# Patch embedding of a vision tower: one matmul over two images instead of one over each

**Profiler page.** How to read it: one execution, slowest core, us unless ns; L and a number is a source line. 1 busy time by engine, 2 the same in 40 slices (tenths; PEclk the granted TensorE clock), 3 DMA queues, 4 the chain that set the end, 5 groups by cost and what they waited for, 6 DMA issues and landing times.

```text
span 3076.9 us, 57288 instructions
## 1 busy us (share of the span) xinstructions
PE 2458.1 (80%) x20869; PEld 1782.4 (58%) x20869; DVE 2099.3 (68%) x4876; ACT 1699.3 (55%) x1648; POOL 730.2 (24%) x633
## 2 busy tenths in 40 slices
PE   3678889897988888887979888979898868564776
PEld 3435656565655656564747575756566646463665
DVE  2488787777868585958686868778686866323444
ACT  0276566666656565656574756566566666121232
POOL 0012131312222121313141403132222212204333
PEclk9688989898988888888889898889898889686988
DMA  7412130303030303030302121120301000005554
GB/s 96 50 16 32 16 40 13 43 13 44 13 44 11 39 8 47 9 47 9 48 9 36 21 30 27 17 39 13 44 13 21 1 9 1 9 1 141 166 159 122
DMA packets 159189, 116.35 MB, mean 38 GB/s; under 512 B 39703, under 2 KB 149207, under 8 KB 158928
## 3 DMA queue, kind: packets, MB, share of 16 engines
q1 hardware_dynamic: 143760, 95.97, 19.8%
q0 software_dynamic: 15104, 16.57, 1.9%
q10 hardware_dynamic: 64, 0.20, 0.0%
HBM read 95.64 MB, written 17.74 MB: 37 GB/s over the span
## 4 chain that ended last, share of the span: by engine, by line
PE 53%; DVE 18%; issue 9%; ACT 6%; POOL 5%; DMA 5%; SPq 3%; DVEq 0%; POOLq 0%; ACTq 0%
PE psum L1366 10%; PE psum L1474 9%; PE psum L1457 9%; PE psum L1301 6%; DVE kbuf L780 5%; ACT trig_buf L1120 4%; POOL rstd L516 3%; DMA trig_buf<-expert_rows 3%; PE psum L1321 2%; PE psum L1488 2%; PE psum L1587 2%; DVE kbuf L788 2%; PE psum L1286 2%; DVE bn L708 2%; DMA patches<-in_x_dram 1%
## 5 line engine op out<-in xcount | busy, mean ns | idle before, releaser
L1120 ACT ACTIVATE trig_buf<-kbuf 128x2320 f32<-128x2320 int16 x512 | 1071.2, 2135 | 187.6 <-DVE kbuf L790 171.6
L1366 PE MATMUL psum<-trig_buf,trig_w 128*32 128x290 f32 x8192 | 698.4, 468 | 163.8 <-ACT trig_buf L1120 114.4
L780 DVE TENSOR_SCALAR kbuf<-x2T,lut_s,lut_b 128x580 int16<-128x580 f32 x1024 | 587.1, 635 | 49.4 <-issue 42.5
L1366 PEld LDWEIGHTS psum<-trig_buf,trig_w 128*32 128x32 f32 x8192 | 237.7, 120 | 470.6 <-ACT trig_buf L1120 191.7
L790 DVE TENSOR_SCALAR kbuf<-kbuf 128x4640 int16<-128x4640 int16 x256 | 360.9, 1410 | 9.2 <-DVE kbuf L788 0.4
L1301 PE MATMUL psum<-patches,patch_w 96*128 96x143 f32 x1024 | 262.9, 424 | 49.9 <-DMA patches<-in_x_dram 40.1
L1474 PE MATMUL psum<-qk_room,attn_room 128*73 128x145 f32 (+1 forms) x2048 | 288.4, 300 | 12.5 <-DVE qk_room L855 7.6
L513 POOL TENSOR_SCALAR ve<-mv 116x5 f32<-116x5 f32 x80 | 29.4, 368 | 1101.2 <-DVE mv L713 1101.2
L1457 PE MATMUL psum<-attn_room,qk_room 128*73 128x145 f32 (+1 forms) x2048 | 285.0, 294 | 3.0 <-POOL attn_room L564 1.8
L1474 PEld LDWEIGHTS psum<-qk_room,attn_room 128*73 128x73 f32 (+1 forms) x2048 | 266.4, 150 | 34.4 <-DVE qk_room L855 15.8
L1301 PEld LDWEIGHTS psum<-patches,patch_w 96*128 96x128 f32 x1024 | 223.7, 249 | 82.8 <-DMA patches<-in_x_dram 43.9
(11 more groups left out here) (286 smaller groups left out, 3359.2 us busy)
## 6 DMA issues: line engine op xcount, KB each, us to landing
patches<-in_x_dram SPq DMA_DIRECT2D x192, 143.0 KB, 4.4
patches<-in_x_dram SPq DMA_DIRECT2D x192, 142.3 KB, 6.0
trig_buf<-in_L_ffn_W_dram SPq DMA_DIRECT2D x88, 256.0 KB, 3.3
trig_buf<-expert_rows SPq DMA_DIRECT2D x44, 258.0 KB, 3.8
trig_buf<-in_L_ffn_b_dram SPq DMA_DIRECT2D x44, 64.0 KB, 3.4
out_dram<-attn_room,tail_ids POOLq DMA_INDIRECT x88, 4.0
expert_rows<-rows,row_index POOLq DMA_INDIRECT x80, 4.5
trig_buf<-b_cols SPq DMA_DIRECT2D x44, 2.0 KB, 3.2
```

The costliest lines, as they stand in the source:

```text
L780: i = v.tensor_scalar(kbuf[:, b, 1, j], x2T[:, :], lut_s[:, n:n + 1], lut_b[:, n:n + 1], ALU.mult, ALU.add)
L1120: a.activation(trig_buf[:, g % 2, cs], kbuf[:, g % KB, cs], ACT.Sin, bias=MINUS_PI, scale=FROM_LUT).then_inc(t_act, 1)
L1366: i = mm(acc_ps[32 * j:32 * j + 32, half, 0:HALF], trig_w[:, at:at + 32], trig_buf[:, g % 2, cs, j, HALF * half:HALF * half + HALF], start ...
```

**Timings so far.**

| what | value |
|---|---|
| median of 3 runs | 3084.1 us (3081.94 to 3085.0) |
| span of the profiled execution | 3076.9 us |
| TensorE matmuls busy | 2458.1 us, 80% |
| VectorE busy | 2099.3 us, 68% |
| ScalarE busy | 1699.3 us, 55% |
| mean granted TensorE clock | 0.870 of full speed |
| embedding matmuls (L1301) | 1024 instructions, 262.9 us busy |
| weight loads of L1301 | 1024 instructions, 223.7 us busy |
| idle time of TensorE before L1301 that a DMA of patches ended | 40.1 us in 8 waits |
| share of L1301 in the chain of waits | 6% |

**Reference program.**

```python
# B, C, P1, P2, PW, PH, D = 64, 3, 16, 16, 11, 13, 128
patches = x.reshape(B, C, PW, P1, PH, P2)
patches = patches.transpose(0, 2, 4, 3, 5, 1).reshape(B, PW * PH, P1 * P2 * C)
proj = jnp.einsum('bnp,dp->bnd', patches, W) + b
out = jnp.concatenate([cls, proj], axis=1) + pos_emb
...
h = h + attn0(layernorm(h)); h = h + ffn0(layernorm(h))
h = h + attn1(layernorm(h)); h = h + moe_block(layernorm(h))
```

**Change tried.** One call of `embed` now makes two images: the moving operand takes both slots, 286 columns with each load of weights in place of 143. It waits for both images and signals once for the pair, so both slots are freed together. `fill(1)` makes the first pair, `fill(2)` and `fill(3)` make nothing, and tick 1 makes the second pair. In the prologue one pair, in place of three images, comes ahead of the preparation of the weights.

```diff
--- before.py
+++ after.py
@@ -72,7 +72,8 @@
 
 TICKS = 2 * NI
 STEP_TICKS = (1, 4, 8, 9, 12, 13, 17, 18, 21, 23, 25, 27)
-EMB_PE = tuple(f"emb{m}" for m in range(IMGS))
+PAIRS = IMGS // 2
+EMB_PE = tuple(f"emb{k}" for k in range(PAIRS))
 EMB_DVE = ("cls", "emb01", "emb23")
 FRONT_PE = ("h0", "x1T", "zg0", "zg1", "cross", "pT", "qT", "attn", "x2T")
 FRONT_ACT = ("h0", "x1Ta", "x1Tb", "pT", "qT0", "qT1", "qT2", "qT3", "x2Ta", "x2Tb")
@@ -389,9 +390,9 @@
             def load(m, c):
 
                 if m < 2:
-                    need(sp, e_pe, EMB_PE, f"emb{m + 2}", c - 1)
+                    need(sp, e_pe, EMB_PE, f"emb{PAIRS - 1}", c - 1)
                 else:
-                    need(sp, e_pe, EMB_PE, f"emb{m - 2}", c)
+                    need(sp, e_pe, EMB_PE, f"emb{m // 2 - 1}", c)
                 for q in range(2):
                     for ch in range(C):
                         at = C * PS * q + PS * ch
@@ -727,7 +728,7 @@
                 need(dve, f_pe, FRONT_PE, "attn", c - 1)
                 v.tensor_copy(h0T[:, :, 0:2], addend[:, 0:2].unsqueeze(1).to_broadcast([D, IMGS, 2])).then_inc(e_dve, 1)
                 for k in range(2):
-                    need(dve, e_pe, EMB_PE, f"emb{2 * k + 1}", c)
+                    need(dve, e_pe, EMB_PE, f"emb{k}", c)
                     v.tensor_tensor(h0T[:, 2 * k:2 * k + 2, 2:N],
                                     fr[:, k, 0:2 * NPATCH].rearrange("d (p n) -> d p n", p=2),
                                     addend[:, 2:N].unsqueeze(1).to_broadcast([D, 2, NPATCH]),
@@ -1292,14 +1293,15 @@
                     i = tr(flat[0:TT, D * t:D * t + D], src[:, TT * t:TT * t + TT], ident[:, :])
                 return i
 
-            def embed(m, c):
-
-                if m == 0:
+            def embed(pair, c):
+
+                if pair == 0:
                     need(pe, f_act, FRONT_ACT, "x2Tb", c - 1)
-                pe.wait_ge(x_loaded[m % 2], 96 * (2 * c + m // 2 + 1))
+                for m in range(2):
+                    pe.wait_ge(x_loaded[m], 96 * (PAIRS * c + pair + 1))
                 for k in range(PS // 2):
-                    i = mm(fr[:, m // 2, NPATCH * (m % 2):NPATCH * (m % 2) + NPATCH], patch_w[:, k],
-                           patches[:, m % 2, :, 2 * k:IW - 1:PS], start=(k == 0), stop=(k == PS // 2 - 1))
+                    i = mm(fr[:, pair, 0:2 * NPATCH].rearrange("d (m w h) -> d m w h", m=2, w=PW), patch_w[:, k],
+                           patches[:, :, :, 2 * k:IW - 1:PS], start=(k == 0), stop=(k == PS // 2 - 1))
                 i.then_inc(e_pe, 1)
 
             def front(tick, c):
@@ -1538,15 +1540,15 @@
                 i.then_inc(b_pe, 1)
 
             pe.wait_ge(copied_w, 16)
-            for m in range(IMGS - 1):
-                embed(m, 0)
+            for pair in range(PAIRS - 1):
+                embed(pair, 0)
             weights()
             pe.wait_ge(su_dve, SU_DVE)
 
             def body(i, embeds=True, fronts=True, trigs=True, backs=True, routes=True):
                 for tick in range(TICKS):
                     if fronts and tick == 1:
-                        embed(IMGS - 1, i + 1)
+                        embed(PAIRS - 1, i + 1)
                     if backs:
                         back(tick, i - 1)
                     if routes:
@@ -1559,7 +1561,7 @@
                 def fill(k):
                     if k == 0 and trigs:
                         trig_end(i)
-                    if k and embeds:
+                    if 0 < k < PAIRS and embeds:
                         embed(k - 1, i + 2)
                 if backs:
                     back_end(i - 1, i if trigs else i - 1, fill)
```

**After the run.** Run time went up by 1.0%.

| | before | after |
|---|---|---|
| median time | 3084.55 us (3081.94 to 3087.46, 4 runs) | 3116.2 us (3115.6 to 3122.41, 4 runs) |
| ratio | | 1.0101, 95% interval 1.0082 to 1.0119 |
| span of the profiled execution | 3076.9 us | 3114.6 us |

The account below looks back on a forecast made before the run. TensorE's instruction sequence was taken to bound the kernel around the embeddings. 3084 + 29 for new idle time - 6 for instructions left out = 3107, less a little slack: 3104 us, 8 times in 10 between 3080 and 3125.

Parts of the forecast that it names:

- The wide matmul: Embedding matmul: held by reading moving columns 16 floats apart, not by clock or weight load; 286 columns take about 480 ns.
- What the instructions left out give back: Embedding matmuls, half as many: a fixed part of 5 to 25 ns goes away 512 times, saving 3 to 13 us, say 6.
- The waits that come out at the end of a body: End of the back stage: two emptied filling places expose 1.5 us for VectorE's L863 and 0.75 us for ScalarE's copies.
- Tick 1, where TensorE has no wait to fill: Embedding work moved to tick 1 or among the scores covers no wait there, leaving 2.2 us of new idle a chunk.
- on the path, in 13 chunks: Chunks with both stages: 2.2 us of new idle time each lies on the path, +29 us in all.
- I take those as nought: Start-up: setup no longer behind the third image, second pair's load starting later; effects of both signs, counted as zero.
- forecast of +20 us: Whole kernel: predicted 3104 us against 3084 before, with a 0.72 chance of slower.

**Why the prediction was right in direction, near in size, and which steps of it failed.**

The measured loss of 32 us (1.0%) comes from two things that came with the wide matmul, the new order of the embeddings and the loading and freeing of images by pairs, and not from the wide matmul itself. Three kernels on one chip show it: before 3092.94 us; with only the places moved, 3102.31 us; with the order and the pairs kept and the wide matmul undone, 3124.39 us. How the loss divides is open: by these medians the order costs 9 us and the pairs 22, by the profiled executions up to the last body 19 us and 8.

How the order costs time is clear. In the kernel before, each chunk had four embeddings of 3.9 us: one among the attention scores, where TensorE never waits and the piece costs its full time, and three at places where TensorE would wait for other engines, so that they cost it less than their length. With two pieces of 7.7 us, a whole pair stands among the scores and two of the three waiting places are empty. The bodies that hold no jump of the loop are 3.3 to 3.6 us longer for it (157 against 160.7 us). With the places moved in this way and every image still multiplied, loaded and freed by itself, those bodies took the same 160.4 to 161.1 us. The pairs cost time in the start-up: there the second pair of a chunk waits 13 to 14 us for pixels.

**The wide matmul: right.** The prediction said that the embedding is held by the reading of its moving columns, which lie 16 floats apart, and not by the load of weights, so that 286 columns take about 480 ns. They took 480 ns. In the Trainium skill, page "Advanced Engine Details and Errata", section "SBUF Cachelines", accesses that each touch another line of 16 bytes pay a penalty; the columns here are 64 bytes apart, and the trace agrees in so far as the 143 columns take 244 ns and eight dense products with 145 columns (L1343) 1.26 us, under 160 ns each. Whether the distance of the columns is the reason wasn't tested by itself.

**What the instructions left out give back: mis-sized.** The prediction put the fixed part of an instruction at 5 to 25 ns, which no row before the change showed, and so the saving at 3 to 13 us, likely 6. It is 0.08 to 0.1 us a pair, 5 to 6 ns an instruction, about 3 us in all.

**The waits that come out at the end of a body: right, but one was missed.** The prediction named 1.5 us for VectorE and 0.75 us for the copies; 1.36 and 0.80 us were measured. The embedding behind the copies had also covered ScalarE's table load and first activation: another 1.4 to 2.6 us of waiting for trig_buf. The sum is 3.6 to 4.8 us, not 2.2. Two more terms were left out, and they nearly cancel: in the bodies without a jump the wait for pixels ahead of tick 1's embedding, 1.6 to 2.4 us, went away, and TensorE was busy 1.9 us longer with the same work, at a granted clock of 0.87 to 0.88 in place of 0.89 to 0.91.

**"Tick 1, where TensorE has no wait to fill": wrong.** Tick 1 is the place at the start of the next body. Without an embedding there, TensorE waits 4.1 to 4.3 us for VectorE's x_tok. With the second pair split over the two emptied places and nothing in tick 1, the kernel took 3116.85 us, no better than the change (3111.92 us on the same chip); with it split over the third place and tick 1, it took 3058.13 us against 3086.55 us for the kernel before on that chip.

**The new idle time "on the path, in 13 chunks": wrong in ten of them.** In the loop the change cost only 0.6 us a body, because it gave something back. Before, image loads at 125 GB/s ran while TensorE and VectorE jumped back, and the jumps took 3.5 to 5.5 us on TensorE and 3.5 to 4.9 us on VectorE. After, the loads of a pair are over before the end of the body and the next ones start after tick 1, so the jumps fall in a quiet time (3 GB/s from 1196 to 1206 us): at most 2.7 us on TensorE, which is the wait for trig_buf for the most part, and 0.7 to 0.9 us on VectorE. So 4.0 us of new waits stand against 4.3 us of idle time at the jump that went. With a tenth of the bytes in the loop's image loads, the kernel before had jumps of 0.7 to 1.1 us and took 3042.08 us in its one timed execution. The prediction said that TensorE hardly idles around the embeddings and didn't speak of this idle time at all, though it is 47.8 us of TensorE's waits in the trace of before.

**The effects on the start-up, "I take those as nought": wrong.** The start-up costs 8.1 us (12.7 us in a second profiled execution, on another chip). Setup and first chunk are faster (first transposes of h0 at 65.9 us instead of 70.5), but the second pairs wait 14.2 and 13.0 us for pixels. With images loaded and freed one by one in the same order, the same mark comes 12.6 us earlier.

The forecast of +20 us against about 32 us measured is the sum of these: too little in the three bodies without a jump (2.2 us each, 3.3 to 3.6 found), too much in the ten with one (2.2 against 0.6), too little at the start (0 against 8). In all bodies that is 23 us forecast, the saving of the wide matmul taken off, and 17 found. That these errors partly cancel, so that the sum came near, is luck and not a merit of the sum. The traces show 25 us; the rest lies in the last stretch, which scatters by 20 us from one execution to another with the same code. How much of the timed difference of 32 us that scatter makes isn't settled; the interval of the ratio is 25 to 37 us.

**What to carry to other kernels.**

- A piece of work that fills a wait is worth as much as the wait. Before two such pieces are merged, list for each place what the engine would wait for without it, up to the next wait that isn't filled; a piece among work that never waits costs its full length. The same work can be cut along its sum (four of eight matmuls here) and the halves spread again.
- Loads that are tied to pairs start later. In the steady bodies, where the loads had slack, that cost nothing here (160.7 us with and without); in the start-up TensorE waited 13 to 14 us for them.
- Look at the "issue" waits at the jumps of a loop, and at what the DMA engines do just then. The bodies with a jump took 162.5 us with the image loads running across it and 157.0 us with a tenth of their bytes, while the wide matmul was worth 0.2 us a body.

**What the runs showed of the hardware.**

- The restart of an engine after a loop's jump took 0.7 to 1.1 us with quiet DMA engines and up to 5.5 us (TensorE) and 7.2 us (VectorE) while image loads ran, at 125 to 137 GB/s in the stretches read.
- An embedding matmul with its columns 64 bytes apart hardly follows the clock: sixteen of them took 4.24 us at the granted clock of 0.5 (1.2 GHz) and 4.05 us at 1.0 (2.4 GHz), four dense products with 290 columns 2.30 us at 0.5 and 1.24 us at 1.0.
- After an idle time of 5.4 us at the jump TensorE came back at the lower clock (granted 0.50 from 1196 to 1202 us, before the change), and sixteen instructions of L1366 that take 1.19 us otherwise took 2.16 us. The same 2.16 us stood behind an idle time of 2.34 us after the change, and 1.19 us behind one of 0.78 us in the kernel with small loads. Against that kernel a body with a jump was 5.5 us longer, of which 3.9 us were idle time at the jump and 1.3 us longer busy time: an idle time can cost more than its length.
